# Attention with a quantized linear layer: order of the Wq Wk^T groups, and who copies the first late queries

**Profile.** How to read it: one execution, slowest core, us unless ns; L and a number is a source line. 1 busy time by engine, 2 the same in 40 slices (tenths; PEclk the granted TensorE clock), 3 DMA queues, 4 the chain that set the end, 5 groups by cost and what they waited for, 6 DMA issues and landing times.

```text
span 354.8 us, 5580 instructions; the slowest of 8 cores (352.1 to 354.8 us)
## 1 busy us (share of the span) xinstructions
PE 332.4 (94%) x1786; PEld 164.9 (46%) x1818; DVE 202.0 (57%) x368; ACT 112.7 (32%) x215; POOL 83.3 (23%) x48
## 2 busy tenths in 40 slices
PE   6798799999998999989999999999999999999684
PEld 6754355554443444444454444444444544444231
DVE  1526686740443443311245478787887878687874
ACT  1314344432000000141256333433453444343630
POOL 8100000001000000000022055253455525345552
PEclk9999999999999999999999999999999999999999
DMA  6999999902500000051053157667577664556134
GB/s 136 200 218 223 248 238 247 246 34 69 170 2 1 0 0 2 0 122 61 0 115 98 30 112 162 159 91 196 122 156 189 169 164 123 113 144 177 31 120 177
DMA packets 44668, 43.16 MB, mean 122 GB/s; under 512 B 34016, under 2 KB 34016, under 8 KB 44640
## 3 DMA queue, kind: packets, MB, share of 16 engines
q1 hardware_dynamic: 40336, 34.41, 37.1%
q0 software_dynamic: 4304, 8.39, 13.7%
HBM read 31.52 MB, written 8.39 MB: 112 GB/s over the span
## 4 chain that ended last, share of the span: by engine, by line
PE 80%; DMA 10%; DVE 4%; issue 3%; POOL 1%; ACT 1%; DVEq 0%; ACTq 0%; SPq 0%; POOLq 0%
PE psF L333 23%; PE psF L403 17%; PE psF L419 15%; PE psBF L432 14%; DMA wv_sb<-wv 7%; PE psBF L386 7%; PE psF L351 3%; DMA xbuf<-x 2%; PE psBF L317 1%; DVE xq L544 1%; DVE st L588 1%; POOL wv_sb L274 1%; DVE st L564 1%; DVE t L581 0%; DVE st L480 0%
## 5 line engine op out<-in xcount | busy, mean ns | idle before, releaser
L292 POOL TENSOR_TENSOR x1b<-x,bb_sb 128x1024 f32<-128x1024 f32 x15 | 35.3, 2351 | 167.0 <-DVE x L556 167.0
L403 PE MATMUL psF<-xnT,QT 128*128 128x512 bf16 (+3 forms) x316 | 61.2, 347 | 0.2
L419 PE MATMUL psF<-Vt,AT_sb 128*128 128x512 bf16 x263 | 60.3, 379 | 0.5
L432 PE MATMUL psBF<-wqt_sb,xqT 128*128 128x512 bf16 x238 | 54.0, 379 | 2.4 <-DVE t L581 2.3
L333 PE MATMUL psF<-wv_sb,xnT 128*128 128x512 bf16 x202 | 46.4, 379 | 0.3
L695 ACT ACTIVATE A_sb<-psF,st 128x1024 bf16<-128x1024 f32 (+7 forms) x24 | 20.5, 859 | 81.5 <-DVE st L525 80.1
L403 PEld LDWEIGHTS psF<-xnT,QT 128*128 128x128 bf16 x320 | 30.2, 98 | 30.5
L419 PEld LDWEIGHTS psF<-Vt,AT_sb 128*128 128x128 bf16 x272 | 26.0, 98 | 29.5 <-issue 0.4
L432 PEld LDWEIGHTS psBF<-wqt_sb,xqT 128*128 128x128 bf16 x240 | 23.4, 98 | 30.6 <-issue 2.8
L521 DVE TENSOR_REDUCE st<-psF 128x1 f32<-128x1024 f32 (+7 forms) x24 | 21.5, 911 | 23.2 <-PE psF L403 13.0
L299 POOL TENSOR_TENSOR outf<-t,x1b 128x1024 f32<-128x1024 f32 x13 | 30.6, 2353 | 16.2 <-DVE t L581 16.2
(11 more groups left out here) (60 smaller groups left out, 298.1 us busy)
## 6 DMA issues: line engine op xcount, KB each, us to landing
xbuf<-x SPq DMA_DIRECT2D x16, 512.0 KB, 12.9
xr<-x SPq DMA_DIRECT2D x16, 512.0 KB, 4.3
y<-outf SPq DMA_DIRECT2D x15, 512.0 KB, 3.1
wv_sb<-wv POOLq DMA_DIRECT2D x4, 512.0 KB, 16.9
wqT_sb<-wqT POOLq DMA_DIRECT2D x4, 512.0 KB, 43.6
wkT_sb<-wkT POOLq DMA_DIRECT2D x4, 512.0 KB, 49.1
wqt_sb<-wqt POOLq DMA_DIRECT2D x1, 2048.0 KB, 9.1
wsb_sb<-wsb SPq DMA_DIRECT2D x1, 512.0 KB, 18.7
```

The source lines that it names most:

```text
L292: g.tensor_add(x1b_of(h)[:], x1[h % 2][:], bb[:]).then_inc(sem["s_x1b"], 1)
L403: ins = te.matmul(psS[k][:, b:b + n], QT[:, kc * S + ti * 128: kc * S + (ti + 1) * 128], xnT[:, c0:c0 + n], start=(kc == 0), stop=(kc == K ...
L419: ins = te.matmul(psMM[:, sl * 512:(sl + 1) * 512], AT_sb[h % 2][:, jj, :], Vt[:, jj * D + sl * 512: jj * D + (sl + 1) * 512], start=(jj = ...
L432: ins = te.matmul(psFF[:, sl * 512:(sl + 1) * 512], xqT_of(j)[:, kc, :], wqt[:, kc * D + sl * 512: kc * D + (sl + 1) * 512], start=(kc == ...
```

**Old kernel.**

- time, median of 3 runs: 357.67 us (357.27 to 418.76)
- profiled execution: its own time: 356.32 us
- profiled execution: span of the slowest core: 354.8 us
- spans of the eight cores: 352.1 to 354.8 us
- mean granted TensorE clock of the cores: 0.992 to 0.999
- busy TensorE (matmul): 332.4 us, 94% of the span
- busy VectorE: 202.0 us, 57%
- busy ScalarE: 112.7 us, 32%
- TensorE's share of the chain that ended last: 80%

**Reference program.**

```python
h = layernorm(x)
K, Q, V = h @ Wk, h @ Wq, h @ Wv
scores = where(causal, Q @ K.T / sqrt(1024), -inf)
x = x + softmax(scores) @ V
h = layernorm(x)
s = maximum(max(abs(h), axis=-1), 1e-6) / 127
q = clip(round(h / s), -128, 127)          # int8
x = x + (q @ weight_q.T) * s * weight_scale + bias
```

**Change tried.** The groups of M are computed with all eight of the left 512 columns first, then the eight of the right. The first four query groups (whose columns of M lie on the left) wait for eight copies of M, the fifth and later ones for all sixteen. Of the late query groups the first four are copied by VectorE, right behind the row maximum of the first tile, with a semaphore of their own; ScalarE copies the other twelve.

```diff
-    groups += [("m", ac, sl) for ac in range(KC) for sl in range(2)]
+    groups += [("m", ac, sl) for sl in range(2) for ac in range(KC)]
...
-            te.wait_ge(sem["s_evW"], NM)
+            te.wait_ge(sem["s_evW"], NM // 2)
             for g in range(NV + NM, NV + NM + NQ):
+                if g == NV + NM + KC // 2:
+                    te.wait_ge(sem["s_evW"], NM)
                 group(g)
 
             def late_queries(f):
 
-                if f >= 2:
-                    te.wait_ge(sem["s_evF"], f - 1)
+                if 2 <= f < FPT + 2:
+                    te.wait_ge(sem["s_evF0"], f - 1)
+                elif f >= 2:
+                    te.wait_ge(sem["s_evF"], f - 1 - FPT)
...
                 if j == 0:
-                    te.wait_ge(sem["s_evF"], NF)
+                    te.wait_ge(sem["s_evF"], NF - FPT)
...
+            def copy_queries(f):
+                v.wait_ge(sem["s_grp"], NV + NM + NQ + f + 1)
+                v.tensor_copy(grp_dst(*groups[NV + NM + NQ + f]),
+                              psFF[:, (f % 2) * 512:(f % 2 + 1) * 512]).then_inc(sem["s_evF0"], 1)
+
             for i in range(NT):
                 h, m, j = i - LAGA, i - LAGA - 1, i - LAG
                 row_max(i)
+                if i == 0:
+
+                    for f in range(FPT):
+                        copy_queries(f)
...
-                late = range(i * FPT, min((i + 1) * FPT, NF))
+                late = range(i * FPT, min((i + 1) * FPT, NF)) if i > 0 else ()
```

More of the change, by code:

```diff
@@ L45 @@
     "s_eps", "s_bn", "s_stat", "s_ln", "s_rstd", "s_xn",
-    "s_trx", "s_xnT0", "s_xnT", "s_grp", "s_evV", "s_evW", "s_evF",
+    "s_trx", "s_xnT0", "s_xnT", "s_grp", "s_evV", "s_evW", "s_evF0", "s_evF",
     "s_sc", "s_max", "s_bias", "s_exp", "s_lsum", "s_linv",
```

**Outcome.** Run time went down by 0.64%.

| | before | after |
|---|---|---|
| time, median of 6 runs each | 357.09 us (356.35 to 418.76) | 354.55 us (353.74 to 355.48) |
| ratio to before, 95% interval | | 0.9936 (0.9918 to 0.9955) |
| profiled execution: its own time | 356.32 us | 355.48 us |
| profiled execution: span of the slowest core | 354.8 us | 353.9 us |
| spans of the eight cores | 352.1 to 354.8 us | 350.1 to 353.9 us |

One of the six runs before, 418.76 us, was slow, with a lower clock on some cores, and the ratio is of the other runs alone, so it differs a little from the ratio of the two medians. The ratio is worth 0.0064 x 357.09 = 2.3 us, with an interval of 1.6 to 2.9 us.

A forecast was written before the change was run, and what follows sets the result against it. TensorE was taken to bound the kernel where the change acts, so only its pauses count: 1.1 + 1.2 = 2.3 us of 357.67 go. Predicted 355.4 us, range 354.2 to 357.4 us.

The forecast's parts named there:

- two pauses of TensorE: Behind the copies of Wm and behind ScalarE's copy of QT: both go, 1.1 + 1.2 = 2.3 us of 357.67.
- The first pause: Before the first query matmul: TensorE's wait for the last copies of Wm goes, saving 1.05 to 1.1 us.
- The second pause: At the third late query group: TensorE's wait for a buffer ScalarE copies behind its exponentials goes, saving 1.2 us.
- the first copy by VectorE: Late queries: a 0.69 us copy ends near 150.3, one microsecond before TensorE wants that bank.
- Both terms: The listed TensorE waits behind the copies of Wm and ScalarE's copy of QT, taken as gains of 1.1 and 1.2 us.
- All that comes later moves with it: Behind the pauses, which stand in series on TensorE's path: later work starts earlier by the whole 2.3 us.
- The copies in VectorE's queue: Around the second tile's row maximum: fourth copy ends near 155.5, at most some tenths given back, not on TensorE.
- The way to a slower kernel that the forecast named: Over TensorE's 332 busy us: a clock granted lower by 1% costs 3.3 us, giving 358.7 us; no separate chance given.

**Why the prediction was right.**

The kernel took 0.9936 of its time before (0.9918 to 0.9955), about 2.3 us of 357.09 us less, and 2.3 us were forecast: two pauses of TensorE, of 1.1 and 1.2 us, were to go. **The main cause is that these two pauses are gone**, in a part of the kernel, from 60 to 320 us, in which TensorE lists no other wait before the change and none after it. Two stretches between marks of the timeline show it. The one from VectorE's first copy of a block of M = Wq Wk^T (`Wm`) out of PSUM to the first query matmul fell from 19.31 to 18.10 us, and the one from the row maximum of the first tile to its first residual, in which the first late query groups run, from 29.20 to 27.82 us, on every core. The 31.35 us between them did not change, and the stretch behind them went from a median of 181.15 to 181.24 us.

That forecast and time agree to a tenth is in part luck: the two stretches lost 1.21 + 1.38 = 2.59 us, not 2.3, and the interval of the measured gain, 1.6 to 2.9 us, holds both.

- **The first pause, forecast at 1.05 to 1.1 us, was worth 1.21 us.** TensorE waited for the last copy of Wm, and with half the columns ready it starts on the queries at once. With the new order of the column groups but the old wait for all sixteen copies, the pause was back and the stretch measured 19.31 us; with the order and the shorter wait, and the late queries left with ScalarE, it measured 18.10 us. So the earlier start brings it, and the order only makes that start possible.
- **The second pause, forecast at 1.2 us, was worth 1.38 us.** TensorE waited, at the third late query group, for a PSUM bank that ScalarE copied only behind two exponentials of 1.1 us each. The forecast put the first copy by VectorE at 1.9 to 2.6 us behind the start of the late queries; it ran from 2.00 to 2.69 us (150.24 and 150.93 against 148.24). TensorE wants that bank 3.46 us behind the start, so 0.77 us were left, where one was forecast. With only one of the four copies moved to VectorE the stretch was the same 27.82 us, so taking the other three off ScalarE had no part in it.
- **Both terms were a little small, for one reason: a listed wait is not the whole of what a pause costs.** This is the term that the forecast sized wrongly, since it took the listed waits as the gain. The idle time counts from the modelled end of the last matmul, and each matmul is drawn 0.379 us long, while in a run without pauses 32 of them begin within 7.07 - 0.379 = 6.69 us, one every 6.69 / 31 = 0.216 us. A pause therefore costs 0.379 - 0.216 = 0.16 us more than the list shows: 1.05 + 0.16 = 1.21 us, and 1.22 + 0.16 = 1.38 us, which is what both stretches lost.
- **"All that comes later moves with it" held.** Neither of the two pauses came back elsewhere: the changed kernel lists no wait of TensorE on Wm or QT (the copied queries), and each part alone took away its own pause and left the other's stretch as it was, so neither needs the other.
- **The copies in VectorE's queue cost TensorE nothing.** The forecast was that they hold up the row maximum of the second tile by some tenths at most, and TensorE not at all. VectorE's last copy of the four ran from 155.41 to 156.10 us. The second tile's row maximum began at 156.43, 0.84 us behind the start of its last matmul at 155.59. In the kernel before it began 0.32 us behind (156.75 against 156.43), so it now comes half a microsecond late, and no TensorE wait follows from it.
- **The way to a slower kernel that the forecast named, a clock lower by 1% for a TensorE with fewer pauses, did not happen.** The mean granted clock of the profiles, 0.990 to 0.995 after against 0.992 to 0.999 before, is a little lower, but not where the change acts: from 60 to 250 us the granted clock was 1.00, that is 2.4 GHz, on all eight cores of both kernels. The 181 us behind the change differ by 0.1 us in the median.

The Trainium skill's page "TensorE: Matmul & The Clock Gate", section "Single matmul latency", states (398 + N) / 2.4 ns for one matmul at the high clock, from which an estimate for N = 512 is 379 ns. The profile draws most of its matmuls with that length, but as it models their ends, this does not confirm the page's figure. The Trainium skill's same page, section "Step-by-step: what each phase is for", states that the drain of one matmul overlaps the fill of the next and gives a gap of 216 ns for N = 512; by the 0.216 us between the starts, at a granted clock of 1.00, the trace agrees.

What the times of the slowest core can't settle: with the earlier start alone the ratio was 0.9981 (0.9957 to 1.0004), with the four moved copies alone 0.9983 (0.9962 to 1.0004). Neither excludes that its part changes nothing, and together they come to less than the whole change's 0.64%. The means over all cores do add up (0.97 + 1.26 = 2.23 us, against 2.32 us for the whole change), and the stages settle it, because they leave out what comes ahead of the change, where most of the scatter is made: in the profiled execution of the changed kernel the cores reached the first copy of Wm 4.0 us apart (91.57 to 95.55 us). What makes that scatter stays open.

**What to carry to other kernels.**

On a kernel whose pace one engine sets, list that engine's waits: each is a gain of known size, as long as no other wait takes its place, if what it waits for can be had earlier, by an order in which the first users need only the first half, or by an engine that is free just then. For pipelined matmuls, work out the price from start to start and not from the listed idle time, which here fell short by 0.16 us a pause. Where a change is worth less than the scatter between executions, measure the stretch between two marks around it on all cores; here such stretches repeated to 0.01 us, while ten and twelve runs of the whole time could not tell 0.3 to 0.4% from nothing.

**What was not expected.**

The stretches from the products of Wq Wk^T to the first residual repeat to 0.01 us over all cores and all six kernels profiled, wherever their code is the same. The scatter between cores lies ahead of them and, with 181.0 to 181.8 us in the last stretch, a little behind them. One copy of 0.69 us put on another engine was worth twice its own length (1.38 us), since TensorE had waited not for the copy but for what stood ahead of it in ScalarE's queue.
